# First stage and both wide attention layers as one block, with the next layer's first keys and values projected in the drain of the stage ahead

## The edit

One block holds the three stages. Eight PSUM banks are allotted once; `Qz` of the first stage and the wide layers' `qk`, `v`, `PT` and low part of the normed rows share one SBUF tile. Waits on semaphores take the place of the block ends. The keys of heads 0 and 1 of a layer are made together in the two halves of `psQ`; the queries of heads 0 and 1 together in `psQ` and `psO`. Head 2 has its keys and queries made apart too. The parts of a norm come straight from PSUM, high part first. The output bias is written into `psO` just ahead of the layer's first output.

```diff
 # Norm: ScalarE writes the high part straight from PSUM, VectorE only the low part
-                link(nc.vector.tensor_copy(self.parts[0][:, c, :], self.hT[:, c, :]))
-                nc.vector.tensor_tensor(self.parts[1][:, c, :], self.hT[:, c, :], self.parts[0]..., ALU.subtract)
+        if self.parts is not None:
+            for c in range(KC):
+                act.wait_ge(self.transposed, c + 1)
+                scaled(self.parts[0][:, c, :], c).then_inc(self.high_ready, 1)
         for c in range(KC):
             act.wait_ge(self.transposed, c + 1)
+            scaled(self.hT[:, c, :], c).then_inc(self.hT_ready, 1)
 # where values and keys of the second layer are made, i is the head in hand
+    def values_at(self, layer, i):
+        if i == 0:
+            return [1] if layer == 0 else []
+        if layer == 0 and i == self.H - 1:
+            return [self.PAIRS]
+        return [self.PAIRS * layer + (i + 1) // 2] if i % 2 == 1 and 3 <= i < self.H - 1 else []
+    def keys_at(self, layer, i):
+        h = {self.H - 2: self.H, self.H: self.H + 2}.get(i)
+        return [h] if layer == 0 and h else []
 # TensorE
-            keys(0)
-            pe.wait_ge(bo_in, 32)
-            nc.tensor.matmul(psO[:, :], ones, bo_row..., start=True, stop=False)
-            normed.tensor(pe)
-            values(0, range(NT // 2))
-            queries(0)
-            values(0, range(NT // 2, NT))
-            queries_and_keys(1)
+        def queries(h0):
+            last = self.together(h0)[-1]
+            bank_free(self.job("q", last))
+            pe.wait_ge(self.normed[h0 // H].high_ready, KC)
+            for half, h in enumerate(self.together(h0)):
+                project(h, 0, self.place("q", half), h_parts, LOW_LAST[0:2])
+            pe.wait_ge(self.normed[h0 // H].parts_ready, KC)
+            for half, h in enumerate(self.together(h0)):
+                ins = project(h, 0, self.place("q", half), h_parts, LOW_LAST[2:])
+            ins.then_inc(s.qk_done, 1)
+        def output(g):
+            if g % PAIRS == 0:
+                layer = g // PAIRS
+                pe.wait_ge(self.bo_in, 32)
+                nc.tensor.matmul(psO, self.ones, self.bo[:, layer * D:(layer + 1) * D]..., start=True, stop=False)
+            ...
+        keys(0)
+        values(0)
+        for layer in range(2):
+            h0 = H * layer
+            self.normed[layer].tensor(pe)
+            if layer == 0:
+                keys(2)
+            queries(h0)
+            queries(h0 + 2)
+            for i in range(H + 2):
+                ...
+                if 3 <= i + 2 < H:
+                    queries_and_keys(h0 + i + 2)
+                for h in self.keys_at(layer, i):
+                    keys(h)
+                ...
+            if layer == 0:
+                values(PAIRS + 1)
 # the block
+        with nc.Block() as block:
+            @block.tensor
+            def _(pe):
+                grouped.tensor(pe)
+                wide.tensor(pe)
+            ...
```

More of the change, by code:

```diff
@@ L7 @@
 from contextlib import ExitStack
+from dataclasses import dataclass
+from typing import Any, Callable
 import concourse.bass as bass
@@ L639, in gpsimd, with gqa_attention @@
                                      ).then_inc(self.ready, 1)
-def gqa_attention(k, X, xT, cT, wq, wk, wv, g_wo, bq, bk, mask, rows, ident, expand, loaded, load, load_act, context,
-                  prepare_more, between):
+@dataclass
+class Programs:
+    tensor: Callable
+    scalar: Callable
+    vector: Callable
+    gpsimd: Callable
+    scored: Any
+    finished: Any
+def gqa_attention(k, banks, shared, X, xT, cT, wq, wk, wv, g_wo, bq, bk, mask, rows, ident, expand, loaded, load_act,
+                  context, prepare_more, between):
     nc = k.nc
@@ new lines, in gpsimd, with pad, zero @@
+    def gpsimd(pool):
+        def pad(i, j):
+            nc.gpsimd.tensor_copy(Qz[own(j), j, pair(i), :].rearrange("p g q -> p (g q)"),
+                                  Qst[own(j), pair(i), :].rearrange("p g q -> p (g q)")).then_inc(padded, 1)
+        def zero(tile):
+            nc.gpsimd.memset(tile, 0.0).then_inc(zeroed, 1)
+        zero(sel[:, 0:2 * G, :].bitcast(F32))
+        zero(rec[:, :])
+        zero(Qz[:, :, 0:G, :].bitcast(F32))
+        zero(Vpad[:, :].rearrange("p a b c d -> p (a b c d)"))
+        pool.wait_ge(zeroed, ZEROS["v"])
+        for j in range(1, J):
+            for i in range(2):
+                if j == 1:
+                    pool.wait_ge(*freed_by(named("qs", i)))
+                pad(i, j)
+        pool.wait_ge(padded, 2 * (J - 1))
+        prepare_more(pool)
+        context.gpsimd(pool)
+        pool.wait_ge(prepared, 1)
+        pool.wait_ge(context.ready, 1)
+        for j in range(J):
+            for i in range(2, 4):
+                if j == 0:
+                    pool.wait_ge(*freed_by(named("qs", i)))
+                pad(i, j)
+        wait_loaded(pool, "out")
+        pool.wait_ge(padded, 2 * (J - 1) + 2 * J)
+        for t in range(NT):
+            ins = nc.gpsimd.tensor_tensor(addend[:, t, :], X[:, t, :], rows["bo"], ALU.add)
+        ins.then_inc(addend_ready, 1)
+        for n in sorted(between):
+            pool.wait_ge(exped, G * n)
+            between[n](pool)
@@ L1286, in mlp, with psq_jobs @@
     k.pop()
+def psq_jobs(g):
+    return 17 * (g // (WIDE_HEADS // 2)) + 2 * (g % (WIDE_HEADS // 2)) + 3
 class WideWeights:
@@ L1404, in wide_head_attention @@
-    Pr = k.sb(f"{name}_Pr", [P, 2, 2, S])
-    PT = k.sb(f"{name}_PT", [P, 2, 2, 2, S], F32R)
-    ctxT = k.sb(f"{name}_ctxT", [P, CTX, 2, S], F32R)
-    key = k.sb(f"{name}_key", [P, 2, H], F32R)
-    key_full = k.sb(f"{name}_key_full", [P, 2, H])
-    hT = k.sb(f"{name}_hT", [P, KC, S])
-    h_parts = [k.sb(f"{name}_hT_{part}", [P, KC, S], F32R) for part in ("high", "low")]
-    normed = Norm(k, f"{name}_norm", X, NT, hT, ident, psS[:, 0:KC], 1e-5, *norm_of, parts=h_parts)
-    nmax = k.sb(f"{name}_nmax", [P, 4])
@@ new lines, in column, with job, place, together @@
+    def column(self, name, h):
+        return self.cols[h // self.H][name][:, h % self.H:h % self.H + 1]
+    def job(self, kind, h):
+        layer, i = h // self.H, h % self.H
+        return 17 * layer + {("k", 1): 1, ("k", 2): 2, ("q", 0): 3, ("q", 1): 3, ("q", 2): 4}.get((kind, i), i + 2)
+    def place(self, kind, half):
+        return self.psQ[:, half * S:(half + 1) * S] if kind == "k" else (self.psQ, self.psO)[half][:, 0:S]
+    def together(self, h):
+        return {0: (h, h + 1), 2: (h,)}[h % self.H]
@@ new lines, in sync, with gpsimd, link, add_key @@
+    def sync(self, sp):
+        w = self.w
+        sp.wait_ge(*self.grouped.finished)
+        for g in range(2):
+            w.load_wo(sp, g)
+        for g in range(w.ALL):
+            if g + 4 < w.ALL:
+                w.load_qkv(sp, g + 4)
+            if g + 2 < w.ALL:
+                w.load_wo(sp, g + 2)
+            for load in self.loads_more.get(g, ()):
+                load(sp)
+    def gpsimd(self, pool):
+        nc, s, w, QK = self.nc, self.s, self.w, self.QK
+        qk, v, v_full, key, key_full = self.qk, self.v, self.v_full, self.key, self.key_full
+        steps = [0]
+        def link(ins):
+            steps[0] += 1
+            ins.then_inc(s.pool_step, 1)
+            pool.wait_ge(s.pool_step, steps[0])
+        def add_key(h):
+            if h >= QK:
+                pool.wait_ge(s.scored, 2 * (h - QK + 1))
+            i = h % self.H
+            for part in range(2):
+                ins = nc.gpsimd.tensor_copy(qk[:, h % QK, part, 2 * S:2 * S + 1],
+                                            key[:, h // self.H, part, i:i + 1].bitcast(F32))
+            ins.then_inc(s.extra_key, 1)
+        def low_v(g):
+            pool.wait_ge(s.v_hi, g + 1)
+            nc.gpsimd.tensor_tensor(v[:, g % 2, 1].rearrange("p t n -> p (t n)"), v_full[:, g % 2],
+                                    v[:, g % 2, 0].rearrange("p t n -> p (t n)").bitcast(F32), ALU.subtract
+                                    ).then_inc(s.v_lo, 1)
+        pool.wait_ge(*self.grouped.scored)
+        pool.wait_ge(*self.grouped.finished)
+        w.load_high(pool, 2, s.qk_done, s.v_done)
+        for slot in range(QK):
+            for part in range(2):
+                ins = nc.gpsimd.memset(qk[:, slot, part, S + self.KS:S + self.KW].bitcast(F32), 0.0)
+        link(ins)
+        for layer, c in enumerate(self.cols):
+            full = key_full[:, layer]
+            link(nc.gpsimd.tensor_tensor(full[:, 0], c["bias_k"], c["bk"], ALU.subtract))
+            link(nc.gpsimd.tensor_tensor(full[:, 1], full[:, 0], c["bq"], ALU.add))
+            link(nc.gpsimd.tensor_copy(key[:, layer, 0], full[:, 1]))
+            link(nc.gpsimd.tensor_tensor(key[:, layer, 1], full[:, 1], key[:, layer, 0].bitcast(F32), ALU.subtract))
+        for h in range(QK):
+            add_key(h)
+        for p in range(w.ALL):
+            g = p + 2
+            early = p == self.PAIRS
```

(193 more changed lines are left out.)

1209 lines of the change are left out of this document (524 added, 685 removed).

## The program it belongs to

```python
# stage 1: grouped attention, then x = layernorm(out @ Wo + bo + x) * gamma + beta
# stages 2 and 3, for i in (1, 2), with H = 16 heads of K = 128 over t = 256 context rows:
h = layer_norm(x, ln_scale[i], ln_offset[i])
qh = (h @ wq[i] + bq[i]).reshape(b, q_len, H, K)
kh = (ctx @ wk[i] + bk[i]).reshape(b, t, H, K)       # needs only the context, not x
vh = (ctx @ wv[i] + bv[i]).reshape(b, t, H, K)       # needs only the context, not x
kh, vh = concat(kh, bias_k[i]), concat(vh, bias_v[i])  # one learned key and value more
w = softmax(qh @ kh.T / sqrt(K))
x = x + (w @ vh).reshape(b, q_len, H * K) @ wo[i] + bo[i]
```

## Where the time went without the edit

| | us |
|---|---|
| median of 3 runs (lowest, highest) | 334.04 (333.17, 334.12) |
| the profiled execution, its own time | 335.16 |
| its span, the slowest of 8 cores (330.1 to 333.4) | 333.4 |
| TensorE busy | 292.1 (88%) |
| VectorE busy | 211.4 (63%) |
| ScalarE busy | 197.7 (59%) |
| GpSimd busy | 152.6 (46%) |

### One profiled run, no edit

The page is one execution under the profiler, slowest core; times in us unless marked ns, Lnnn a source line. Parts: engine busy times, 40 slices in busy tenths (PEclk is TensorE's granted clock), DMA queues, the critical chain, the costliest instruction groups (busy, mean ns, idle before and its releaser), DMA issues. The chain is left out here.

```text
span 333.4 us, 6610 instructions; the slowest of 8 cores (330.1 to 333.4 us)
## 1 busy us (share of the span) xinstructions
PE 292.1 (88%) x2304; PEld 258.3 (77%) x2304; DVE 211.4 (63%) x576; ACT 197.7 (59%) x532; POOL 152.6 (46%) x204
## 2 busy tenths in 40 slices
PE   5899998689899999987889999999879796988766
PEld 5677776458899999985879999999768674765455
DVE  0489998546788877864378877878540143878320
ACT  8589998244766766665256766666443251687342
POOL 7355952327657788782169577663600202000000
PEclk9979999969999999999599999999999999999969
DMA  4799345052547655563055566991300001500000
GB/s 136 175 337 332 128 147 205 0 161 94 201 147 222 208 188 161 204 220 128 1 188 144 196 205 174 262 328 70 129 1 2 0 0 39 214 0 2 0 3 16
DMA packets 10514, 44.75 MB, mean 134 GB/s; under 512 B 1137, under 2 KB 2161, under 8 KB 9202
## 3 DMA queue, kind: packets, MB, share of 16 engines
q1 hardware_dynamic: 7890, 30.17, 27.5%
q0 software_dynamic: 2448, 13.63, 12.9%
q10 hardware_dynamic: 144, 0.52, 0.6%
HBM read 44.19 MB, written 0.13 MB: 133 GB/s over the span
## 5 line engine op out<-in xcount | busy, mean ns | idle before, releaser
L1635 ACT ACTIVATE wide_psS<-wide_psS,wide_nmax 128x257 f32<-128x257 f32 x64 | 28.4, 444 | 44.8 <-DVE wide_nmax L1691 44.8
L1353 POOL TENSOR_TENSOR wide_qkv<-wide_qkv_full,wide_qkv 128x768 fp32r<-128x768 f32 x22 | 40.1, 1844 | 2.0 <-DMA wide_qkv<-in_qkv 1.8
L1458 POOL TENSOR_TENSOR wide_v<-wide_v_full,wide_v 128x512 fp32r<-128x512 f32 x16 | 20.6, 1288 | 27.4 <-ACT wide_v L1629 27.4
L939 ACT ACTIVATE gqa_Sm<-gqa_Sm,gqa_nmax 128x256 f32<-128x256 f32 x64 | 31.9, 502 | 2.0 <-DVE gqa_nmax L1054 1.7
L1674 DVE SCALAR_TENSOR_TENSOR wide_qk<-wide_psQ,first_a,wide_qk 128x512 fp32r<-128x512 f32 x32 | 23.9, 746 | 11.1 <-ACT wide_qk L1622 11.1
L1569 PE MATMUL wide_psC<-wide_PT,wide_v 128*128 128x256 f32 x192 | 30.4, 294 | 0.0
L1546 PE MATMUL wide_psS<-wide_qk 128*128 128x258 f32 x192 | 29.4, 286 | 0.5 <-DVE wide_Pr L1701 0.5
L1622 ACT ACTIVATE wide_qk<-wide_psQ,first_a 128x512 fp32r<-128x512 f32 x32 | 22.0, 689 | 12.0 <-PE wide_psQ L1509 11.7
L1701 DVE TENSOR_SCALAR wide_Pr<-wide_psS,wide_rec 128x256 f32<-128x256 f32 x64 | 28.0, 480 | 1.1
L1580 PE MATMUL wide_psO<-wide_wo,wide_ctxT 128*128 128x256 f32 x192 | 25.9, 282 | 0.8 <-DVE wide_ctxT L1712 0.8
L1546 PEld LDWEIGHTS wide_psS<-wide_qk 128*128 128x128 f32 x192 | 25.7, 191 | 1.1 <-DVE wide_Pr L1701 0.9
(11 more groups left out here) (254 smaller groups left out, 760.3 us busy)
## 6 DMA issues: line engine op xcount, KB each, us to landing
wide_qkv_full<-in_qkv SPq DMA_DIRECT2D x16, 768.0 KB, 4.5
wide_qkv<-in_qkv POOLq DMA_DIRECT2D x11, 768.0 KB, 5.0
wide_wo_full<-in_wo SPq DMA_DIRECT2D x16, 256.0 KB, 3.8
wide_qkv_last<-in_qkv POOLq DMA_DIRECT2D x5, 768.0 KB, 4.7
value_rows<-in_bv SPq DMA_DIRECT2D x2, 1024.0 KB, 11.1
learned_value_rows<-in_bias_v SPq DMA_DIRECT2D x2, 1024.0 KB, 14.8
mlp_w<-in_w_fc SPq DMA_DIRECT2D x2, 1024.0 KB, 12.7
mlp_w<-in_mlp_w SPq DMA_DIRECT2D x2, 1024.0 KB, 7.7
```

What stands on the lines that cost most here:

```text
L939: nc.scalar.activation(Sm[:, m % SM, at], Sm[:, m % SM, at], ACT.Exp, bias=nmax[:, m % SM, x:x + 1], scale=-1.0, accum_out=sums[:, m // (2 ...
L1353: pool.tensor_tensor(self.qkv[g % self.QKV_RING][:, 1, piece], self.qkv_full[:, g % 2, piece], self.qkv[g % self.QKV_RING][:, 0, piece].bi ...
L1635: nc.scalar.activation(psS[:, n % RING, 0:KS], psS[:, n % RING, 0:KS], ACT.Exp, bias=nmax[:, n % 4:n % 4 + 1], accum_out=sums[:, h % 2, qt ...
```

## Expected

TensorE was taken to bound the wide layers, latency chains the hand-overs. Second hand-over summed to -0.3 us (-2.4, +1.4 first head, +2.4 drain, +1.1 bias, block end counted), first to 0; about -0.4 us used: 333.6 us, range 330.8 to 336.2.

## On the chip

New time over old: 1.018, so slower.

The changed kernel takes 340.35 us (median of 4 runs, 337.98 to 340.58), the kernel before 333.92 us (4 runs). The ratio is 1.018, interval 1.013 to 1.023: slower by 6.4 us. The profiled execution took 340.58 us, its span on the slowest core is 338.6 us. Ratios leave out two single executions in which the chip was in a slower state: one of 357.2 us of the kernel without the early projections, one of 340.72 us of the kernel with its last wait out.

What follows compares the result with a forecast made beforehand.

Steps and rivals of the forecast that it cites:

- Bias, 1.1 us a layer: Output bias matmul, free in the norm before, now stands where TensorE is full: 1.1 us more in each wide layer.
- First hand-over, nothing gained in all: Into the first wide layer: 0.3 us earlier, 0.8 us less in the first head, 1.1 us later for bias: 0.
- Second hand-over, first maximum 2.4 us earlier: Between the wide layers: block end gone, queries start on high parts, keys and values ready; first maximum 2.4 us earlier.
- First heads of the second layer, 1.4 us more: Behind the second hand-over: the first head lacks a low part and a values copy on VectorE, 1.4 us more.
- Drain, 2.4 us for 30 matmuls of early keys and values, the rest to fall into idle time: End of first wide layer: 30 matmuls, 3.6 us, partly hidden in a window with 1.84 us idle; 2.4 us charged.
- Together -0.4 us, nothing behind the hand-overs: Whole kernel: second hand-over -0.3 us, first 0, together about -0.4 us; 333.6 us, no measurable change (chance 0.27 within 0.3%).
- The way to a longer time that the forecast named: Half clock through both new hand-overs, drain paying all 3.6 us: some 2.5 us more, 336.3 us; chance of slower 0.33.

Runs made afterwards that it cites:

- both kernels of the second chip: Kernel before with unread matmuls in both idle spots: 335.07 us, ratio 0.997; changed kernel without VectorE's wait ending the second wide layer: 339.47 us, ratio 1.0097.

## Review

### Why the kernel became slower, and why the forecast missed

The changed kernel took 6.4 us more (340.35 against 333.92 us). Two causes of about like size were shown: falls of TensorE's clock in stages that the change doesn't touch, and TensorE work that now stands where TensorE has no idle time.

**The clock in the stages behind the change: 2.6 to 3.4 us.** The three first stages were joined into one block. At its end VectorE waits for its own last addition before the block closes. This makes TensorE's idle spot ahead of the MLP 1.28 us long instead of 1.03. Behind it the granted clock falls from 2.4 to 1.2 GHz in three of eight cores, and in those again 24 us later, behind a second idle spot of 1.10 us; a stretch with 20 matmuls in 4 us then has 9 or 10. Three more cores fall behind the second spot alone. The slowest core sets the time: its part behind the last wide head took 103.8 us, that of the slowest core before 99.5 us. Shown from both sides: unread matmuls in the two spots took 3.4 us off the changed kernel (340.35 to 336.99 us) and 1.0 us off the kernel before (336.08 to 335.07 us, not clear of noise); the kernel before with the first spot lengthened to 1.23 us, and nothing else changed, lost 2.8 us (334.96 to 337.73 us); with the wait taken out of the changed kernel the spot is 1.06 us, no core falls behind it, and the ratio drops from 1.018 to 1.010. What stays open is the second spot. It is 1.10 us in both kernels, and yet six cores fall there in the changed kernel and one before; with the second layer's keys and values made at its own start four cores fell there and one behind the first spot, and the kernel took 340.35 us all the same. It was never filled or changed alone, so why it has more falls, and what it costs by itself, isn't shown.

The Trainium skill, page "TensorE: Matmul & The Clock Gate", section "What's actually happening", says that "the default state is throttled, and activity releases the throttle"; these traces agree as far as they go, since with useless work in both spots none of the 16 cores of two kernels fell there. The Trainium skill says in the same section that the window in which activity is watched is free-running and does not restart with the kernel; the traces allow this, since the same program fell in some cores and not in others, but no run tests it.

**Work put where TensorE is full: 2.1 us net, on the medians of 8 cores.** From the fifth to the last head the first wide layer went from 49.4 to 51.3 us, at full clock, and the second from 49.4 to 50.2. The output bias, made during the layer's norm before, costs 1.0 us a layer ahead of the first output (moved behind the first score, the stretches are 50.3 and 49.2 us). Two heads' keys cost 1.0 us (50.3 us without the early projections). Between the first wide layer's last maximum and its finished x, the drain, early keys and values cost 2.3 us (11.9 us instead of 9.6; 83 matmuls in core 5 up to the last output's, not 62). Given back were 1.0 us in the first heads of layer 1, 1.5 us from the finished x to the first maximum of layer 2, and 0.3 us in its first heads. With both spots filled in both kernels the changed one is still 1.0% slower, 3.4 us on the slowest core.

The forecast was 333.6 us, 330.8 to 336.2, by this sum, whose terms add to -0.3 us and not to the -0.4 us that it used:

- *Bias, 1.1 us a layer.* Right: 1.0.
- *First hand-over, nothing gained in all.* Right: the first maximum comes at 77.3 us, not 77.4, the first heads win 1.0 us, the bias takes it.
- *Second hand-over, first maximum 2.4 us earlier.* The mechanism was right, its size not: 12.3 to 10.8 us on the median of the cores, 1.5 us. In core 5 the chain of three pairs of high and low parts ran at half clock longer (0.67 of full over the window; 0.74 in core 0 before).
- *First heads of the second layer, 1.4 us more.* On the median 0.3 us; only the one core whose clock stayed up had 1.5 (15.2 us, not 16.7). Seven of eight cores show 3.4 to 6.8 us of half clock in these heads, none before. That fewer matmuls are left for them fits this, but was not tested by itself.
- *Drain, 2.4 us for 30 matmuls of early keys and values, the rest to fall into idle time.* Too small: 1.0 us ahead of the last maximum, and from there to the finished x 11.9 us instead of 9.6, 3.3 in all, nearly the full 3.6 us of the 30 matmuls; 0.3 us of it is a wait for GpSimd's low weights. That early projections pay for themselves or not was the right question: taken out, the kernel takes the same 340.35 us.
- *Together -0.4 us, nothing behind the hand-overs.* This step failed. Up to the tail the medians add to +2.1 us, not -0.4, by the gain of the hand-over and the heads that was too large and the drain that was too cheap. And the sum had no term at all for the tail, which it took as fixed because no arithmetic there changes; the tail was about half of the loss (2.6 to 3.4 of 6.4 us). The way to a longer time that the forecast named was the clock, at 336.3 us, but at the two hand-overs and not behind them, and for one core, not for the slowest of eight.

### What to carry to other kernels

When all engines meet at a block's end, the length of TensorE's idle spot there is part of the design: 0.2 us more cost 2.8 us in the kernel before, in code that nobody touched. So after moving work, look at the granted clock core by core over the whole span, and judge by the slowest core. Cheap work (a bias made during a norm) is only cheap where it stands: moved into the full stretch it cost 1.0 us of its 1.1. Work pulled ahead into a drain that was already 81% busy (7.76 of 9.60 us) cost there what it saved later.

### What the runs showed of the hardware

- The clock fell to half behind the idle spot at the end of the second wide layer in 8 of 24 cores at 1.28 us (3 in the changed kernel, 4 with its bias earlier, 1 without its early projections) and in 4 of 8 at 1.23 us (kernel before, lengthened), in none of 8 at 1.03 us, in none of 8 at 1.06 us and in none of 16 where the spot was filled.
- Behind the second spot, 1.10 us in all kernels where it was not filled, 6 of the 12 cores that had fallen at the first fell again, for 6.8 us each. Of the 36 that had not, 12 fell, for 3.4 or 6.8 us.
- A bias matmul with a stationary of one row, put into the first heads where the clock was low, went with up to 17 us of half clock in place of 7 to 14, in five of eight cores. This was seen, its cause was not tested.
- Besides full and half, a granted clock of 0.81 stands in three of the traces, inside the wide layers for 3.5 to 15 us at a time with TensorE busy (98 matmuls in 14 us, where full clock had 105 in 12). It came in both cores of a pair, at the same point of their spans within 1 us and for the same length: cores 4 and 5 of the changed kernel without its early projections; 2 and 3, 4 and 5, 6 and 7 of both kernels of the second chip, and in one of these also 0 and 1. What sets it off was not tested.
